# Causal attention: where a pair's value sums, denominators and the turn of the maxima stand in TensorE's order

## What was changed

`tops` of the pair before moves from the pair's end to between its fourth and its fifth score (behind the side products that follow the fourth). `bottoms` stays at the end. The turn of the maxima moves from behind the third score to behind the fifth, which is behind the value sums. No instruction is added or dropped.

```diff
@@ side_plan
             if q == 1:
                 spots[q] += [use("behind", s) for s in second]
-            if q == 2:
+            if q == HG:
                 spots[q] += [use("turn", s) for s in turns]
@@ attend, block.tensor
                     take_scores(p, q // HG, q % HG)
                     for u in plan[p][q]:
                         use_side(u)
-                if p >= 1:
-                    tops(p - 1, 0)
-                    tops(p - 1, 1)
+                    if q == HG - 1 and p >= 1:
+                        tops(p - 1, 0)
+                        tops(p - 1, 1)
                 if p >= 2:
                     bottoms(p - 2)
```

## What the kernel has to compute

```python
scores = jnp.einsum('bthd,bshd->bhts', q, k)
scores = scores * mask
attn = jax.nn.softmax(scores / T ** 0.5, axis=-1)
out = jnp.einsum('bhts,bshd->bthd', attn, v).reshape(B, T, H * Dh)
return out @ Wo
```

## Where the time went without the edit

| | |
|---|---|
| profiled execution, time | 3710.85 us |
| its span | 3709.1 us |
| TensorE busy | 3362.6 us (91%) |
| VectorE busy | 2398.6 us (65%) |
| ScalarE busy | 1545.8 us (42%) |
| GpSimd busy | 1990.3 us (54%) |
| TensorE busy, 700 to 3000 us | 2188.8 of 2300 us, granted clock 0.99 |
| GpSimd's add of half a pair (L628), 640 of them | 1939 ns mean |
| VectorE's maximum of a side product (L681), 1536 | 678 ns mean |
| ScalarE's exponential (L773), 2560 | 535 ns mean |

### Its profile

How to read it: one execution, slowest core, us unless ns; L and a number is a source line. 1 busy time by engine, 2 the same in 40 slices (tenths; PEclk the granted TensorE clock), 3 DMA queues, 4 the chain that set the end, 5 groups by cost and what they waited for, 6 DMA issues and landing times. The chain is left out here.

```text
span 3709.1 us, 55551 instructions
## 1 busy us (share of the span) xinstructions
PE 3362.6 (91%) x19692; PEld 2037.6 (55%) x19692; DVE 2398.6 (65%) x5244; ACT 1545.8 (42%) x3153; POOL 1990.3 (54%) x1597
## 2 busy tenths in 40 slices
PE   8999998999999999999999999999999975777886
PEld 6888885445554545555554555554554521566664
DVE  4333335777767777777677777777777713577776
ACT  2222222455555555555555555555555540111111
POOL 0000004467566675666657756667566550477776
PEclk9999997999999999999999999999999987999998
DMA  4545546121322313223223133232221013443332
GB/s 176 187 170 189 189 170 157 47 72 40 75 65 63 81 45 75 61 58 76 56 73 75 36 79 71 53 81 55 71 64 49 21 45 144 137 142 133 123 137 74
DMA packets 213004, 344.72 MB, mean 93 GB/s; under 512 B 19829, under 2 KB 56693, under 8 KB 212265
## 3 DMA queue, kind: packets, MB, share of 16 engines
q1 hardware_dynamic: 212776, 341.76, 31.1%
HBM read 205.37 MB, written 134.23 MB: 92 GB/s over the span
## 5 line engine op out<-in xcount | busy, mean ns | idle before, releaser
L773 ACT ACTIVATE probs<-ps_scores 128x512 f32<-128x512 f32 (+3 forms) x2560 | 1241.1, 535 | 1108.0 <-PE ps_scores L825 506.8
L628 POOL TENSOR_TENSOR probs<-probs 128x1024 f32<-128x1024 f32 (+2 forms) x640 | 1227.8, 1939 | 605.4 <-PE ps_top L883 605.4
L681 DVE TENSOR_REDUCE maxima<-ps_side 128x1 f32<-128x512 f32 x1536 | 988.5, 678 | 300.1 <-PE ps_side L846 298.6
L846 PE MATMUL ps_side<-k_stack,q_stack 96*128 96x512 f32 (+3 forms) x2560 | 1074.2, 424 | 94.0 <-DVE maxima L681 53.2
L825 PE MATMUL ps_scores<-q_stack,k_stack 98*128 98x512 f32 (+3 forms) x2560 | 978.8, 388 | 14.6 <-ACT probs L773 13.5
L825 PEld LDWEIGHTS ps_scores<-q_stack,k_stack 98*128 98x128 f32 x2560 | 486.2, 190 | 339.9 <-issue 176.8
L846 PEld LDWEIGHTS ps_side<-k_stack,q_stack 96*128 96x128 f32 x2560 | 498.6, 195 | 312.0 <-DVE maxima L681 171.7
L678 DVE CUSTOM_DVE_ANT_0 ps_side<-ps_side,mask_qk 128x128 f32<-128x128 f32 (+3 forms) x1024 | 494.9, 494 | 157.3 <-PE ps_side L846 156.2
L883 PE MATMUL ps_top<-probs,v_in 128*32 128x512 f32 (+3 forms) x5120 | 545.3, 544 | 0.0
L894 PE MATMUL ps_bottom<-probs,ones 128*32 128x512 f32 (+1 forms) x2560 | 308.9, 554 | 2.4 <-POOL probs L628 2.4
L147 POOL TENSOR_TENSOR var_eps<-moments,eps 128x4 f32<-128x4 f32 x16 | 3.2, 200 | 498.1 <-DVE moments L166 498.1
(11 more groups left out here) (162 smaller groups left out, 4094.7 us busy)
## 6 DMA issues: line engine op xcount, KB each, us to landing
qk_scr<-qk_out SPq DMA_DIRECT2D x128, 512.0 KB, 2.8
q_stack<-qk_scr SPq DMA_DIRECT2D x192, 256.0 KB, 5.1
k_stack<-qk_scr SPq DMA_DIRECT2D x192, 256.0 KB, 5.0
x_in<-in_L_attn_x SPq DMA_DIRECT2D x32, 1024.0 KB, 10.1
att_scr<-att_out SPq DMA_DIRECT2D x64, 512.0 KB, 3.1
attT<-att_scr SPq DMA_DIRECT2D x32, 1024.0 KB, 8.1
v_scr<-v_out SPq DMA_DIRECT2D x64, 256.0 KB, 2.0
v_in<-v_scr SPq DMA_DIRECT2D x16, 1024.0 KB, 8.3
```

Source lines behind the costliest of these rows:

```text
L628: pool.tensor_tensor(probs[:, one, hs, w0:CH], probs[:, one, hs, w0:CH], probs[:, other, hs, w0:CH], ALU.add).then_inc(pair_summed, 1)
L681: nc.vector.tensor_reduce(to, scores, AX.X, ALU.max).then_inc(side_read, 1)
L773: nc.scalar.activation(probs[:, probs_buffer(p, half), h, w0:CH], ps_scores[:, n % BANKS, w0:CH], ACT.Exp, scale=SCALE).then_inc(probs_rea ...
L846: nc.tensor.matmul(ps_side[:, u.bank, 0:width], q_stack[0:QK_ROWS, c, h, tb * P:(tb + 1) * P], k_stack[0:QK_ROWS, par, h, sc * CH:sc * CH ...
```

## Forecast, written ahead of the run

TensorE was taken to set the attention's time, though not at its own pace. Per unmasked pair, 0.8 us loss less 0.3 switch and 0.1 waits gives 0.4, 77 us over 192 pairs: 3633 us, range 3570 to 3695.

## Timing with the edit

Run time stayed within half a per cent, up by 0.16%.

The changed kernel took 3714.28 us (median of 20 runs) against 3708.55 us before (20 runs): a ratio of 1.0016, 95% interval 1.0010 to 1.0023. The 75 us that were forecast did not come.

The account below looks back on a forecast made before the run.

Parts of the forecast that it names:

- GpSimd's add begins half a pair earlier: Value sums ahead of the fifth score let GpSimd's add finish before the second block's exponentials; ScalarE's waits were 225.4 us.
- The turn's wait of 23.1 us: TensorE's recorded wait at the turn of the maxima, 23.1 us in all, was to go mostly.
- The second switch of TensorE from wide to narrow work and back: Price of splitting the narrow block between the fourth and fifth score: 0.3 us a pair.
- The three parts: Leaving narrow work, entering it, and first wide products without weights loaded ahead: 0.1 us each per pair.
- the 192 unmasked pairs gain 0.4 us each: Net gain over the attention's pairs: 77 us from 192 unmasked pairs, about nothing from 128 masked with shorter tiles.
- The loss before: Time lost in a pair's second half, 2.77 against 1.73 us; put at 0.8 us a pair, the rest wider tiles.
- The rival: Only recorded waits go, at best 0.3 us a pair; the switch costs 0.45 in all 320: about 3755 us; slower, 0.13.

## Review

### Why the prediction was wrong

The main cause: the change could not start GpSimd's add (of a pair's two key blocks) earlier in the pairs that matter, because GpSimd takes its program in order and the division of a finished step's output stands ahead of the add, waiting for VectorE's last reciprocal at the pair's end. GpSimd's wait for the reciprocal grew from 233.2 to 383.4 us; in one such pair the add came 5.5 us after it could, and ScalarE waited 1.71 and 1.10 us for its two halves. With nothing but the add put ahead of the division the changed kernel took 3665.9 us instead of 3714.3: 48.3 of the 81 us by which the forecast of 3633 us was missed (the prediction's own sum, 77 us off 3708, gives 3631). The new place of the turn (the transposing of a step's maxima) is 25 us more.

- "GpSimd's add begins half a pair earlier, so it should be over before the second block's exponentials need its buffer." This step failed. It looked at what the add waits for (the value sums) and not at what stands ahead of it in GpSimd's own program, and put the division at nothing. Elsewhere it is true; in the fourth pair after a step's end the add is late, and the one or two pairs behind it pay 0.3 to 0.8 us each (the changed kernel against the same with the add put first). The Trainium skill, page "PSUM — Partial Sum Buffer", section "Engine vs sequencer instructions", calls the queues of ScalarE, VectorE and GpSimd strict FIFO. The traces agree: the add started 5.5 us late behind a division that it does not depend on, and 0.1 us after the value sums once it stood first.
- "The turn's wait of 23.1 us should mostly go too." This failed as well. The wait is for a bank that ScalarE's weight reads, and the next side product inherits it: 42.5 us of such waits after, against 23.1 and 19.2 us on two lines before. In its new place the turn adds a chain of its own (22.4 us of TensorE's recorded waits for its reading). With the turn alone put back the changed kernel took 3689.3 us, 25.0 less; with the turn alone moved the kernel before took 3723.1 us, 15.5 more. The two do not lie in the same pairs: the first was gained in steps' first pairs, the second was lost mainly in fifth pairs.
- The second switch of TensorE from wide to narrow work and back, put at 0.3 us a pair, was sized right: the seventh pair of a step of 8, where no wait of TensorE is recorded before, went from 7.26 to 7.59 us. The three parts, two of them estimated without a row, came out at 0.10 to 0.11 us each (medians of that pair's starts).
- That the 192 unmasked pairs gain 0.4 us each and the 128 masked ones (a step's last two) about nothing: in the profile of the changed kernel the unmasked ones are 22 us shorter in all instead of 77, the masked ones 25 us longer. With the add put first and the turn put back they are 59 us (0.31 us each) and 6 us shorter, the 6 being less than the 10 us that six of them gained by the clock (last section). So the size was near as an average, over places that run from 0.9 us shorter (second of 4) to 0.3 longer (second of 8). The loss before, taken as 0.8 us from a single pair, is 0.5 to 1.3 us in the third and fourth pairs of 6 and 8 and the second of 4 (gain plus 0.33).
- The rival, that only the switch's cost would remain, fell. With both obstacles cleared the same split took 3643.2 us, 66.5 below the kernel before measured beside it; so the changed kernel's time is about a gain of that size less 48 and 25 us. How much of the 66.5 belongs to the split alone stays open: the add's new place on the unsplit kernel brought other waits (3923.9 us, and 3764.9 us with ScalarE's copy of the divided output moved later) and could not be priced there. Outside the pairs with those waits the later of the two profiles is about 17 us shorter than before at equal clock, an estimate.

### What to carry to other kernels

When a producer is moved earlier, read the consumer's program from the top: on an engine that takes its work in order, whatever stands ahead of the consumer and waits for something late keeps it late, and a busy share of 54% says nothing about that. A wait that a moved instruction leaves behind can be inherited by the next one on the same buffers, as here, so before moving an instruction out of a wait ask whether the wait is its own. A single stretch of the timeline gives the gain of one kind of pair; the sum needs the period of every kind of pair.

### What the runs showed of the hardware

A wait of TensorE of 2.5 us cost twice. In the kernel before with the add first (3923.9 us), after TensorE had waited 2.48 us for ScalarE, the following work ran at half its pace. The windows around that wait (busy us and instructions of PE, PEld, DVE, ACT, POOL; granted clock; DMA share; GB/s):

```profile
1253.00:1257.60 4.60, 4.60 (x23) 2.47 (x15) 3.19 (x9) 2.17 (x5) 4.60 (x2) 1.00 0.01 2
1257.60:1260.10 2.50, 0.02 (x2) 0.00 (x1) 0.98 (x4) 1.17 (x3) 2.34 (x5) 0.72 0.04 10
1260.10:1264.60 4.50, 4.50 (x18) 1.30 (x22) 0.69 (x1) 1.43 (x3) 0.28 (x1) 0.50 0.01 4
...
1266.00:1273.00 7.00, 7.00 (x45) 3.55 (x41) 4.38 (x11) 4.13 (x8) 6.84 (x7) 1.00 0.16 59
```

The granted clock is 1.00 before the wait, 0.50 for 4.5 us behind it, and 1.00 again from 1266 us. The value sums there took 3.64 us, where the changed kernel's took 1.92. The Trainium skill, page "TensorE: Matmul & The Clock Gate", section "What's actually happening", has two levels, 1.2 and 2.4 GHz; the rows' 0.50 and 1.00 are these two. The wait and the low clock behind it are why this pair took 12.4 us instead of 7.4. The clock also fell without such a wait: in the profile of the kernel before, six of the sixteen fourth pairs of a step of 4 took 9.2 us where nine others took 7.54. In one of them the granted clock was 0.51 from 980.24 to 983.20 us, behind a recorded wait of only 0.61 us; the same pair 150 us later had the same wait and kept 1.00. What decides between them no run here shows. In the profile of the changed kernel none of the sixteen took over 8.4 us; but with the turn alone moved, without the split, fifteen of them took 7.54 as well, so it is not the split that decides. The six slow ones are worth about 10 us (6 x 1.7, an estimate) of the gain in that place.
